# A convolution with binary weights: the weights' loads worked off in halves of the draws, two units in one operation, narrower zeroing, and the statistics of two image triples in another order

### Which function is being tuned?

```python
A = m * m + sum(z * z, axis=0) / 100.0
inv = rsqrt(A)
w = (rv @ (z * inv))[0] + m * inv
bw = sign(w)                                  # 256 x 256 x 3 x 3
v = group_norm(x, 32 groups, eps=1e-5)
out = x + conv3x3(sign(v), bw, padding=1) * alpha
```

### What does the change do?

All loads, not only the last, are worked off in two parts of four draws each; an operation on ACT or DVE covers both units of a load, with three draws of four on ACT and one on DVE. The squares' buffer now holds one load, and each part has its own semaphore. Units are finished one load later on each engine (inverse, product, sign) rather than two and three units later. The first image is loaded after the second load of weights rather than after the third. The sums of images 2 and 5 change engines: ACT takes half of image 2, DVE takes both halves of image 5. ACT's statistics of the third triple move out of the first triple's list into the second's, and later statistics move with them. GpSimd zeroes only the borders of the signs, and `mix` waits for rv alone, not for alpha.

```diff
-MQ = 4
+MR = 2
 QR = 4
-ACT_DRAWS = 6
+ACT_DRAWS = 3
...
-        a_ps = conv_ps[3:5]
-        q_ps = [conv_ps[2], wt_ps[0], wt_ps[1]]
-        taps_ps = [wt_ps[2], wt_ps[2], wt_ps[2], wt_ps[2], wt_ps[0], a_ps[0]]
-        consts_loaded = sem("consts_loaded")
-        z_loaded = [sem(f"z_loaded{i}") for i in range(ZR)]
-        last_loaded = sem("last_loaded")
+        q_ps = [conv_ps[2], conv_ps[3], conv_ps[4], wt_ps[0]]
+        a_ps = wt_ps[1:3]
+        taps_ps = [conv_ps[1], conv_ps[1], conv_ps[1], conv_ps[2], conv_ps[3], wt_ps[1]]
+        rv_loaded = sem("rv_loaded")
+        alpha_loaded = sem("alpha_loaded")
+        part_loaded = [[sem(f"part_loaded{p}_{i}") for i in range(ZR)] for p in range(K // KQ)]
         x_loaded = [sem(f"x_loaded{i}") for i in range(SLOTS)]
         stored = [sem(f"stored{i}") for i in range(SLOTS)]
         const_step = sem("const_step")
...
-        def loaded_part(p):
-            return (last_loaded, 16 * KQ) if p == 1 else (z_loaded[(LOADS - 1) % ZR],
-                                                          Z_DMAS * ((LOADS - 1) // ZR) + 16 * (KQ + 1))
-        def part_number(c, p):
-            return c + 2 * p + 1
+        def loaded(c, p):
+            return part_loaded[p][c % ZR], 16 * (KQ + 1 - p) * (c // ZR + 1)
...
-                    loaded = last_loaded if c == LOADS - 1 and kq == 1 else z_loaded[c % ZR]
                     for j in range(KQ):
-                        sp.dma_start(z_sb[:, c % ZR, kq, j], z_v[kq, h, :, :, j, cols]).then_inc(loaded, 16)
+                        sp.dma_start(z_sb[:, c % ZR, kq, j], z_v[kq, h, :, :, j, cols]
+                                     ).then_inc(part_loaded[kq][c % ZR], 16)
                     if kq == 0:
-                        sp.dma_start(m_sb[:, c % ZR], m_v[h * P:(h + 1) * P, cols]).then_inc(loaded, 16)
+                        sp.dma_start(m_sb[:, c % ZR], m_v[h * P:(h + 1) * P, cols]
+                                     ).then_inc(part_loaded[kq][c % ZR], 16)
...
             for c in range(LOADS):
                 load_weights(c)
-                if c == LOADS - 6:
+                if c == 1:
                     load(0, 0, 0, True)
             for i in range(1, SLOTS):
                 if i == OWN_SLOTS:
                     sp.wait_ge(q_done, UNITS)
-                    sp.wait_ge(z_squares_done, part_number(UNITS - 1, 1))
-                    sp.wait_ge(dve_squares_done, part_number(UNITS - 1, 1))
+                    sp.wait_ge(z_squares_done, part_number(LOADS - 1, 1, 1))
+                    sp.wait_ge(dve_squares_done, part_number(LOADS - 1, 1, 1))
                 load(0, i // TRI, i % TRI, True)
...
-            def q_sums(c, kq):
-                cols = slice(c % 2 * CW, (c % 2 + 1) * CW)
-                for j in range(KQ):
-                    mm = pe.matmul(q_ps[c % 3][j * QUAD:(j + 1) * QUAD, 0:CW], mix[:, kq],
-                                   z_sb[:, c // 2 % ZR, kq, j, cols], start=kq == 0, stop=kq == K // KQ - 1)
-                if kq == 0:
+            def q_sums(c, p):
+                pe.wait_ge(*loaded(c, p))
+                for u in range(2):
+                    unit, cols = 2 * c + u, slice(u * CW, (u + 1) * CW)
+                    if p == 0:
+                        need(pe, w_done, unit - 3)
                     for j in range(KQ):
-                        pe.matmul(q_ps[c % 3][j * QUAD:(j + 1) * QUAD, 0:CW], one[:, j * QUAD:(j + 1) * QUAD],
-                                  m_sb[:, c // 2 % ZR, cols], start=False, stop=False)
-                return mm
...
-                need(pe, a_full, c - 1)
-                a_sums(c, 0)
-            def second_a(c):
-                pe.wait_ge(z_squares_done, part_number(c, 1))
-                pe.wait_ge(dve_squares_done, part_number(c, 1))
-                a_sums(c, 1).then_inc(a_done, 1)
+                        mm = pe.matmul(q_ps[unit % 4][j * QUAD:(j + 1) * QUAD, 0:CW], mix[:, p],
+                                       z_sb[:, c % ZR, p, j, cols], start=p == 0, stop=p == 1)
+                    if p == 1:
+                        mm.then_inc(q_done, 1)
+                if p == 0:
+                    for u in range(2):
+                        for j in range(KQ):
+                            pe.matmul(q_ps[(2 * c + u) % 4][j * QUAD:(j + 1) * QUAD, 0:CW],
+                                      one[:, j * QUAD:(j + 1) * QUAD], m_sb[:, c % ZR, u * CW:(u + 1) * CW],
+                                      start=False, stop=False)
+            def a_sums(c, p):
+                for u in range(2):
+                    unit = 2 * c + u
+                    pe.wait_ge(z_squares_done, part_number(c, p, u))
+                    pe.wait_ge(dve_squares_done, part_number(c, p, u))
+                    if p == 0:
+                        need(pe, a_full, unit - 1)
+                    for j in range(KQ):
+                        mm = pe.matmul(a_ps[u][j * QUAD:(j + 1) * QUAD, 0:CW], hundredth[:],
+                                       z_sq[:, p * KQ + j, u * CW:(u + 1) * CW], start=p == 0, stop=p == 1)
+                    if p == 1:
+                        mm.then_inc(a_done, 1)
+                    elif u == 1:
+                        mm.then_inc(a_first_done, 1)
...
             pe.wait_ge(const_step, CONST_STEPS)
             pe.wait_ge(mix_step, K)
-            for c in range(TWIN):
-                unit_q(c)
-                if c >= 1:
-                    unit_a(c - 1)
+            for c in range(LOADS):
+                for p in range(K // KQ):
+                    q_sums(c, p)
+                    a_sums(c, p)
                 if BUILD_AT <= c < BUILD_AT + TAP_ROUNDS:
                     pack_early(c - BUILD_AT)
-            first_q(TWIN)
-            unit_a(TWIN - 1)
-            first_q(TWIN + 1)
-            first_a(TWIN)
-            first_a(TWIN + 1)
-            second_q(TWIN)
-            second_q(TWIN + 1)
-            second_a(TWIN)
-            second_a(TWIN + 1)
+            pe.wait_ge(w_done, DONE_EARLY)
+            pe.wait_ge(w_sign_done, DONE_EARLY)
+            pack(TAP_ROUNDS, 0)
+            pack(TAP_ROUNDS + 1, 0)
+            pe.wait_ge(a_full, UNITS - 1)
+            pack(TAP_ROUNDS + 2, 0)
+            pe.wait_ge(act_wts_done, 1)
             pe.wait_ge(dve_wts_done, 2)
-            pe.wait_ge(w_sign_done, TWIN)
-            pack(TAP_ROUNDS, 0)
-            pe.wait_ge(w_done, TWIN)
-            pack(TAP_ROUNDS + 1, 0)
-            pe.wait_ge(a_full, TWIN + 1)
-            pack(TAP_ROUNDS + 2, 0)
-            pe.wait_ge(act_wts_done, 1)
             pe.wait_ge(signs_done, 1)
             products(0, FIRST[0], 0, 0, TAPS)
             pe.wait_ge(w_sign_done, UNITS)
...
-            def part_squares(c, p):
-                act.wait_ge(*loaded_part(p))
-                need(act, a_done, c - SQ + 1)
-                squares(c, p * KQ, (p + 1) * KQ - 1)
+                act.dma_start(alpha_sb[:, h:h + 1], alpha_v[h]).then_inc(alpha_loaded, 16)
+            def part_squares(c, p, c0=0, c1=2 * CW):
+                act.wait_ge(*loaded(c, p))
+                if p == 0:
+                    need(act, a_first_done, c)
+                else:
+                    need(act, a_done, 2 * c)
+                nc.scalar.activation(z_sq[:, p * KQ:p * KQ + ACT_DRAWS, c0:c1], z_sb[:, c % ZR, p, 0:ACT_DRAWS, c0:c1],
+                                     ACT.Square).then_inc(z_squares_done, 1)
...
-            for c in range(TWIN):
-                if c >= INV_LAG:
-                    unit_inv(c - INV_LAG)
-                if c >= SIGN_LAG:
-                    unit_sign(c - SIGN_LAG)
-                unit_squares(c)
-                if c == TWIN - 4:
-                    deviation(0, 0, 0, 1)
-                    act.wait_ge(borders_zero, 1)
-                if c == TWIN - 3:
-                    half_signs(0, 0, 0, 0, 0)
-                if c == TWIN - 2:
-                    half_signs(0, 0, 0, 0, 1)
+            for c in range(LOADS - 1):
+                part_squares(c, 0)
+                if c >= 1:
+                    unit_inv(2 * c - 2)
+                    unit_inv(2 * c - 1)
                 if c == BUILD_AT + 2:
                     copy_taps(1)
-            unit_inv(TWIN - 2)
-            unit_sign(TWIN - 3)
-            part_squares(TWIN, 0)
-            unit_sign(TWIN - 2)
-            part_squares(TWIN + 1, 0)
-            unit_inv(TWIN - 1)
-            part_squares(TWIN, 1)
-            unit_sign(TWIN - 1)
-            part_squares(TWIN + 1, 1)
-            unit_inv(TWIN)
-            unit_inv(TWIN + 1)
-            unit_sign(TWIN)
-            unit_sign(TWIN + 1)
+                part_squares(c, 1)
+                if c >= 1:
+                    unit_sign(2 * c - 2)
+                    unit_sign(2 * c - 1)
+                if c == LOADS - 4:
+                    deviation(0, 0, 0, 1)
+                    act.wait_ge(borders_zero, 3)
+                if c == LOADS - 3:
+                    half_signs(0, 0, 0, 0, 0)
```

(215 more changed lines are left out.)

58 lines of the change are left out of this document (19 added, 39 removed).

### What did one profiled run look like?

The page is one execution under the profiler, slowest core; times in us unless marked ns, Lnnn a source line. Parts: engine busy times, 40 slices in busy tenths (PEclk is TensorE's granted clock), DMA queues, the critical chain, the costliest instruction groups (busy, mean ns, idle before and its releaser), DMA issues.

```text
span 505.9 us, 8283 instructions
## 1 busy us (share of the span) xinstructions
PE 470.1 (93%) x2656; PEld 393.7 (78%) x2656; DVE 413.7 (82%) x842; ACT 325.9 (64%) x561; POOL 24.2 (5%) x70
## 2 busy tenths in 40 slices
PE   0679899779999999999999999999999999999994
PEld 0334479568888888888888888888888888888994
DVE  4657678678988988988889889889889889897696
ACT  1476868858677577667676676766775676763430
POOL 8200000000000000000000000000000000000100
PEclk9988999979999999999999999999999999999998
DMA  7999978046758669578568577576586685653264
GB/s 269 397 396 395 399 271 324 1 150 233 259 208 298 232 213 318 192 254 279 204 241 295 190 253 278 205 278 250 196 316 222 225 317 197 243 198 128 100 241 169
DMA packets 45917, 124.37 MB, mean 246 GB/s; under 512 B 3648, under 2 KB 4160, under 8 KB 45888
## 3 DMA queue, kind: packets, MB, share of 16 engines
q1 hardware_dynamic: 45456, 124.01, 67.4%
q10 hardware_dynamic: 432, 0.01, 0.0%
HBM read 72.62 MB, written 51.38 MB: 245 GB/s over the span
## 4 chain that ended last, share of the span: by engine, by line
PE 85%; DVE 4%; DMA 4%; ACT 3%; SPq 2%; issue 1%; ACTq 0%; DVEq 0%; POOL 0%
PE conv_ps L444 80%; DMA x_sb<-in_L_conv_Z_dram 3%; DVE mix L750 2%; SPq L292 2%; PE conv_ps L381 1%; PE conv_ps L352 1%; DMA alpha_sb<-in_L_conv_alpha_dram 1%; ACT signs L599 1%; PE wt_ps L352 1%; ACT unread L585 1%; DVE bn L835 1%; ACT unread L583 1%; PE conv_ps L356 1%; DVE low L903 1%; DVE whole L895 0%
## 5 line engine op out<-in xcount | busy, mean ns | idle before, releaser
L444 PE MATMUL conv_ps<-signs,wts 128*128 128x492 f32 (+6 forms) x1962 | 421.4, 377 | 6.7 <-ACT part L612 5.5
L444 PEld LDWEIGHTS conv_ps<-signs,wts 128*128 128x128 f32 x1962 | 368.1, 189 | 59.4 <-ACT part L612 6.3
L612 ACT ACTIVATE part<-conv_ps 128x492 int32<-128x492 f32 (+3 forms) x109 | 61.7, 566 | 134.1 <-PE conv_ps L444 131.4
L599 ACT ACTIVATE signs<-x_sb,shift,rstd 128x784 fp32r<-128x784 f32 x128 | 126.1, 1035 | 5.0 <-DVE shift L882 5.0
L895 DVE SCALAR_TENSOR_TENSOR whole<-conv_ps,part 128x492 int32<-128x492 f32 (+3 forms) x109 | 71.1, 652 | 45.3 <-PE conv_ps L444 37.2
L903 DVE SCALAR_TENSOR_TENSOR low<-whole,conv_ps 128x492 f32<-128x492 int16 (+3 forms) x109 | 70.9, 650 | 3.7
L919 DVE SCALAR_TENSOR_TENSOR x_sb<-whole,alpha_sb,x_sb 128x784 f32<-128x784 int16 (+1 forms) x68 | 66.8, 983 | 0.9
L919 DVE SCALAR_TENSOR_TENSOR x_sb<-low,alpha_sb,x_sb 128x784 f32<-128x784 f32 (+1 forms) x68 | 66.7, 981 | 0.0
L835 DVE BATCH_NORM_STATS2 bn<-x_sb 128x6 f32<-128x392 f32 x122 | 62.3, 553 | 0.0
L583 ACT ACTIVATE unread<-x_sb 128x784 bf16<-128x784 f32 x61 | 51.6, 846 | 0.2
L585 ACT ACTIVATE unread<-x_sb 128x784 bf16<-128x784 f32 x61 | 51.5, 845 | 0.0
(11 more groups left out here) (57 smaller groups left out, 169.6 us busy)
## 6 DMA issues: line engine op xcount, KB each, us to landing
x_sb<-in_x_dram SPq DMA_DIRECT2D x64, 784.0 KB, 5.6
out_dram<-x_sb SPq DMA_DIRECT2D x63, 784.0 KB, 3.9
x_sb<-in_L_conv_Z_dram SPq DMA_DIRECT2D x64, 288.0 KB, 6.6
m_sb<-in_L_conv_M_dram SPq DMA_DIRECT2D x8, 288.0 KB, 6.5
out_dram<-x_sb SPq DMA_DIRECT2D x2, 392.0 KB, 2.5
alpha_sb<-in_L_conv_alpha_dram ACTq DMA_DIRECT2D x2, 0.5 KB, 4.5
rv_sb<-in_L_conv_rv_dram ACTq DMA_DIRECT2D x1, 4.0 KB, 3.0
```

Of the source, the lines that this page charges most:

```text
L444: mm = pe.matmul(sums_of_tile(b, at, skip, drop), wts[:, ch, kh * KW + kw], e, start=n == 0, stop=n == PRODUCTS - 1, skip_group_check=True)
L599: nc.scalar.activation(o, x_sb[:, slot_of(t, j), h].rearrange("p (a b) -> p a b", b=W), ACT.Sign, bias=shift[:, t % BODY, j, h:h + 1], sca ...
L612: nc.scalar.activation(part[:, at, 0:columns(b)], conv_ps[at][:, 0:columns(b)], ACT.Copy, scale=-FRACTION / PACK, bias=FRACTION / 2).then_ ...
```

### How fast was the old version?

| what | value |
|---|---|
| median of three executions | 507.36 us (506.43 to 507.82) |
| profiled execution, its own time | 507.6 us |
| its span in the trace | 505.9 us |
| PE busy | 470.1 us, 93% |
| PE weight load busy | 393.7 us, 78% |
| DVE busy | 413.7 us, 82% |
| ACT busy | 325.9 us, 64% |
| POOL busy | 24.2 us, 5% |
| HBM over the span | 245 GB/s |
| products L444 | 1962, mean 377 ns of one, 421.4 us busy |
| half an image's signs on ACT, L599 | 128, mean 1035 ns |
| squares of a whole unit on ACT, L543 | 18, mean 1471 ns |
| `mix` on DVE, L750 | 2, mean 8651 ns |
| first products begin | 69.76 us |
| stretch 120 to 160 us | PE busy 40.00 us, 185 products, granted clock 1.00 |

### Did it help?

The kernel now needs 1.3% less time.

The changed kernel takes 500.85 us (500.81 to 500.91) where the kernel before took 507.54 us beside it: ratio 0.9872, 95% interval 0.9855 to 0.9889, so 6.7 us faster. The direction is as forecast, but the range of 490.0 to 500.5 us is missed by 0.35 us and the gain is about half of the 13.0 us forecast. The profiled execution took 500.82 us with a span of 499.1 us; before they were 507.6 and 505.9 us.

A forecast was written before the change was run, and what follows sets the result against it. PE is never idle from 120 us, so the begin of the unbroken products and the first triples' stops count. Gains of 7.1, up to 6.7 and 2.5 us make 16.3; less 3.3, 494.4 us, range 490.0 to 500.5.

The forecast's parts named there:

- a new wait: Second triple: the deviation, now ahead of the fourth fraction, needs a late DVE turn; about 2 us taken off.
- slower handovers: Weights' end: some handovers will be slower; 1.3 us taken off the gain.
- Step 1: Weights' stage: without a backlog, the unbroken products run on from 65.5 us instead of 72.6, a gain of 7.1 us.
- the last weights land at 59.6 us: End of the weights' loads: 2.4 MB of images come last, 6.0 us at 398 GB/s; the change cannot move this landing.
- the 4.1 us of before: Weights' end: time from the last squares to the products that run on, taken as the same after the change.
- Step 2: First triples: PE's waits of 1.24 and 5.46 us for ACT's early statistics go, a gain of up to 6.7 us.
- Step 3: Behind the long wait: 15 products took 5.75 us at clock 0.55 instead of 3.2 us, a gain of 2.5 us.
- The forecast's other side: Weights' stage: low clock, backlog stays, larger gap in second triple; about 508.5 us; within 0.3% 0.03, slower 0.04.

### Why was the prediction wrong?

**The main cause of the 6.7 us.** The change is two nearly independent parts. With the weights' stage (and the zeroing) alone the kernel took 502.64 us, 4.3 us less than the kernel before on the same chip; with the new order of the statistics alone 504.84 us, 2.1 us less. The larger part is the weights' stage: PE and ACT no longer have earlier units to work off when the last half of the last load lands. It lands at the same time (61.87 us before, 62.03 us after), but ACT's last squares end at 63.8 us instead of 68.5, and the unbroken products begin at 68.6 us instead of 72.6. About half of that comes from working on the halves of all loads: when the seven earlier ones waited for the whole load, the kernel took 503.05 us, 2.2 us more; what carries the other half was not separated. The early `mix` and the narrow zeroing, alone, gave nothing (ratio 1.0008, 0.9998 to 1.0019).

The forecast added up 7.1 us for the earlier begin of the products, up to 6.7 us of PE's waits and 2.5 us of slow clock, and took off 2 us for a new wait and 1.3 us for slower handovers: 13.0 us. Its direction and its mechanisms were right. Two terms were mis-sized: the landing of the last weights, and the new wait together with the clock behind it.

**Step 1, the begin of the products: mechanism right, size 4.0 us instead of 7.1.** The term that failed is "the last weights land at 59.6 us". It divided bytes by the mean rate, back from the time at which the engines would be through with the images behind the weights (where it also left out the share of 0.17 from 66 to 68 us, which is 0.3 us). The last half was usable only at 62.0 us, 2.4 us later, and this was so in the kernel before too. It was not held up by the images' loads behind it: kept back until the weights were there, they left it at 62.0 us, with the DMA share falling from full over 0.82 and 0.31 to 0.04 in the three microseconds before. In that run the bytes would be through at 60.1 us at the mean rate, the last packet is through at 61.5 us, and the semaphore is full at 61.95 us. So 1.4 us is the long thin end, and 0.4 us lies between the last packet and the semaphore. The Trainium skill, in "DMA: Bandwidth & Descriptors", section "Why a DMA increments its semaphore by 16 and not by 1", says that a transfer runs on up to 16 engines that finish independently and that its semaphore counts them all. The trace agrees: in the changed kernel the 16 increments of one image's load come between 61.55 and 63.97 us. Why some engines are later than others stays open. The other 0.7 us is the way from the last squares to the products: 4.8 us (63.8 to 68.6) where the 4.1 us of before were carried over; PE now stands idle for 0.68 us there until ACT has the signs that it packs first. That is of the kind for which 1.3 us had been taken off.

**Step 2, PE's waits in the first triples: 2.0 us instead of 4.7.** That ACT's early statistics caused the old waits was right: in the new order both are gone. The new wait, priced at "about 2 us", was seen at the right place with the right cause and mis-sized: it is 3.9 us, and another 0.8 us follows one triple later. ACT's deviation and two signs stand ahead of the fraction that PE needs, and they wait for a variance that DVE makes 8.0 us after it has turned the sums (97.9 to 105.9 us), since an output, the sums of two tiles and the statistics of two half images lie between; ACT stands idle for over 6 of these. When these steps were made in one go, with the turn at the same time, the variance was ready 4.7 us earlier and the kernel took 497.01 us, 3.8 us less. Making the turn alone one tile earlier made it worse (502.79 us): the turn then waited 2.3 us for ACT, and the negative mean, which stayed a tile behind the variance, came 2.0 us later.

**Step 3, the slow clock behind the wait: 0.8 us instead of 2.5.** The size of the old loss was right: 2.5 us, by the starts of the same products in both traces. But the forecast counted all of it as gained while it priced a new wait of 2 us, and so took for granted that PE would run at full clock behind that one. The new wait of 3.9 us drops the granted clock to 0.50 again, from 109.9 to 113.4 us, and 1.7 us is lost once more. A wait of 2 us would not have been free either: with the steps on DVE joined, PE still stood idle for 1.92 us, and the clock was at 0.50 from 127.7 to 131.1 us.

**Together:** 4.0 + 2.0 + 0.8 = 6.8 us, as between the spans, against 7.1 + 4.7 + 2.5 - 1.3 = 13.0 us. The begin fell short by 3.1 us and the waits with their clock by 4.4 us; of these 7.5 us, 1.3 us had been taken off already. The forecast's other side, a low clock in the weights' stage with the backlog kept, did not come: the clock was at 0.50 from 24.6 to 31.4 us, as it was before from 34.3 to 41.2 us, and at 1.00 from there to the new wait, and the backlog went. Its 508.5 us came without a sum.

### What carries over to other kernels?

When a stage ends with a transfer, take the end from the semaphore or the wait of the engine that uses it, not from bytes by the mean rate: here that was 2.4 us of a forecast gain of 7.1 us, and the trace of the kernel before already had the number (61.87 us). When statistics feed an engine that works through a fixed list, count all that lies on the other engine between the first step of the chain and the last; the steps in one go were worth 3.8 us where moving the first step alone lost 1.9. A wait of 3.9 us on PE cost its length and another 1.7 us of slow clock; a forecast that leaves a wait of some microseconds in place should price the clock behind it too. To price it, compare the starts of the same products in two traces rather than counts of neighbouring stretches.

### What did the runs show of the hardware?

- A small operation on DVE lasted as long as a large one on GpSimd beside it. Before, two `mix` operations of 128 x 32 elements took 8.7 us together, from 6.53 to 15.27 us, and ended with the zeroing of 128 x 10464 elements that GpSimd had begun at 6.39 us and that took 8.82 us. In the kernel before with the early `mix` and the zeroing cut to the borders (0.40, 0.71 and 0.47 us) the same two took 0.43 us. They also began 2.7 us earlier there, beside other work of GpSimd, so it is likely but not shown that the zeroing held them up: no run changed it alone. The two lines of the kernel before are those of DVE and of GpSimd at the foot of this list.
- The clock level after an idle PE: after 3.9 us without products the granted clock was 0.50 from 0.9 us after the first product on, until 4.3 us after it. After 1.92 us without products (joined steps) it was at 0.50 from 1.2 to 4.6 us after the first product. After 1.24 us (before) and 0.78 us (after) it stayed at 1.00, as it did through the gaps of up to 0.7 us in the weights' stage of the changed kernel from 40 to 68 us.
- The transfers of one queue ran at about 400 GB/s. With nothing queued behind it, the last one's last packet was through 1.4 us after the bytes by that rate, and its semaphore was full 0.4 us after that. In the changed kernel one transfer's 16 increments came over 2.4 us.

```profile
6.53 8.74 DVE L750 TENSOR_SCALAR mix<-select,rv_sb 128x32 f32<-128x32 f32 x2 [6.53 <-DMA alpha_sb<-in_L_conv_alpha_dram]
...
6.39 8.82 POOL L721 MEMSET signs<- 128x10464 f32 x1
```
